# The first expert product in three single passes over high and low parts

### Which function is being tuned?

```python
h = jax.nn.relu(jnp.einsum('bsh,hi->bsi', x, w1[e]) + b1[e])   # 256 -> 640
h = jnp.einsum('bsi,ih->bsh', h, w2[e]) + b2[e]                # 640 -> 256
out = out + mask[..., None].astype(x.dtype) * (w_e * h)
```

### What was edited?

The transposed rows and w1 are each kept as a rounded high part (type float32r) and a low part, the rest. ScalarE makes the high parts by a copy, VectorE the low parts by a subtraction. Each float32 product of the first product becomes three single passes: high by high, high w1 by low rows, low w1 by high rows. The second product stays float32. ScalarE makes the high part of w1 of the next tile at the start of its turn, ahead of the Relus; VectorE makes both low parts ahead of the scaling of y. The load of w1 waits for the low part that last read its buffer, no longer for the product.

```diff
@@ -977,7 +977,10 @@
         w2_raw = [sb(f"w2_raw{p}", [128, FM, D]) for p in range(2)]
         b1_c = [sb(f"b1_c{p}", [128, FM]) for p in range(2)]
         b2_b = [sb(f"b2_b{p}", [128, D]) for p in range(2)]
-        xT = sb("xT", [128, KD, RT])
+        xT_hi = sb("xT_hi", [128, KD, RT], F32R)
+        xT_lo = sb("xT_lo", [128, KD, RT], F32R)
+        w1_hi = [sb(f"w1_hi{p}", [128, KD, FF], F32R) for p in range(2)]
+        w1_lo = [sb(f"w1_lo{p}", [128, KD, FF], F32R) for p in range(2)]
         hid = [sb(f"hid{p}", [128, FM, RT]) for p in range(2)]
         y_t = [sb(f"y_t{p}", [128, RB, D]) for p in range(OUT)]
         b2_w = [sb(f"b2_w{p}", [128, D]) for p in range(2)]
@@ -1015,7 +1018,10 @@
         b1_in = [sem(f"b1_in{p}") for p in range(2)]
         b2_in = [sem(f"b2_in{p}") for p in range(2)]
         xT_done = sem("xT_done")
+        xT_hi_ready = sem("xT_hi_ready")
         xT_ready = sem("xT_ready")
+        w1_hi_ready = sem("w1_hi_ready")
+        w1_ready = sem("w1_ready")
         h_done = sem("h_done")
         h_relu = sem("h_relu")
         slot_ready = sem("slot_ready")
@@ -1142,7 +1148,7 @@
             def load_weights(t, par):
                 expert = sp.value_load(table[0:1, bass.ds(t, 1)], min_val=0, max_val=NE - 1)
 
-                wait(sp, h_done, FM * (t - 1))
+                wait(sp, w1_ready, t - 1)
                 sp.wait_ge(always, 1)
                 sp.dma_start(w1_raw[par][:], w1[expert]).then_inc(w1_in[par], 16)
 
@@ -1191,7 +1197,13 @@
             def x_copy(t):
 
                 wait(act, h_done, FM * t)
-                act.activation(xT[:].rearrange("p k t -> p (k t)"), xT_ps[:], ACT.Copy).then_inc(xT_ready, 1)
+                act.activation(xT_hi[:].rearrange("p k t -> p (k t)"), xT_ps[:], ACT.Copy).then_inc(xT_hi_ready, 1)
+
+            def w1_high(t):
+
+                wait(act, w1_in[t % 2], 16 * (t // 2 + 1))
+                wait(act, h_done, FM * (t - 1))
+                act.activation(w1_hi[t % 2][:], w1_raw[t % 2][:], ACT.Copy).then_inc(w1_hi_ready, 1)
 
             act.wait_ge(always, 1)
             act.dma_start(results[0], zero[:, 0:1, 0:D].broadcast_to([128, TPP, D])).then_inc(res_cleared, 16)
@@ -1199,8 +1211,11 @@
             load_b2(0, 0)
             wait(act, xT_done, 1)
             x_copy(0)
+            w1_high(0)
 
             def turn(t, par, s):
+                if on(t + 1):
+                    w1_high(t + 1)
                 if on(t):
                     for c in range(FM):
 
@@ -1296,11 +1311,22 @@
                     dve.wait_ge(y_stored[(t - AHEAD) % OUT], 16 * RB * ((t - AHEAD) // OUT + 1))
                 dve.tensor_tensor(slot[t % AHEAD][:], no_slot[:], of_rows, ALU.add).then_inc(slot_ready, 1)
 
+            def low_parts(t):
+                wait(dve, w1_hi_ready, t + 1)
+                dve.tensor_tensor(w1_lo[t % 2][:], w1_raw[t % 2][:], w1_hi[t % 2][:].bitcast(F32),
+                                  ALU.subtract).then_inc(w1_ready, 1)
+                wait(dve, xT_hi_ready, t + 1)
+                dve.tensor_tensor(xT_lo[:].rearrange("p k t -> p (k t)"), xT_ps[:],
+                                  xT_hi[:].rearrange("p k t -> p (k t)").bitcast(F32),
+                                  ALU.subtract).then_inc(xT_ready, 1)
+
             places(0)
+            low_parts(0)
 
             def turn(t, par, s):
                 if on(t + 1):
                     places(t + 1)
+                    low_parts(t + 1)
                 if on(t - 1):
 
                     expert = dve.value_load(table[0:1, bass.ds(t - 1 + 2 * TILES, 1)], min_val=0, max_val=NE)
@@ -1358,14 +1384,15 @@
 
             def turn(t, par, s):
                 if on(t):
-                    wait(pe, w1_in[par], 16 * nth(s, par))
+                    wait(pe, w1_ready, t + 1)
                     wait(pe, xT_ready, t + 1)
                     for c in range(FM):
 
                         wait(pe, h_relu, FM * (t - 1) + c + 1)
                         for k in range(KD):
-                            ins = pe.matmul(h_ps[c][:, 0:RT], w1_raw[par][:, k, 128 * c:128 * c + 128], xT[:, k, :],
-                                            start=(k == 0), stop=(k == KD - 1))
+                            for p, (w, v) in enumerate(((w1_hi, xT_hi), (w1_hi, xT_lo), (w1_lo, xT_hi))):
+                                ins = pe.matmul(h_ps[c][:, 0:RT], w[par][:, k, 128 * c:128 * c + 128], v[:, k, :],
+                                                start=(k == 0 and p == 0), stop=(k == KD - 1 and p == 2))
                         ins.then_inc(h_done, 1)
                 if on(t + 1):
                     transpose_x(t + 1)
```

### Where does the old version spend its time?

How to read it: one execution, slowest core, us unless ns; L and a number is a source line. 1 busy time by engine, 2 the same in 40 slices (tenths; PEclk the granted TensorE clock), 3 DMA queues, 4 the chain that set the end, 5 groups by cost and what they waited for, 6 DMA issues and landing times. The chain is left out here.

```text
span 2522.0 us, 60661 instructions
## 1 busy us (share of the span) xinstructions
PE 2297.9 (91%) x23534; PEld 1911.4 (76%) x23534; DVE 1486.7 (59%) x3219; ACT 1166.0 (46%) x2765; POOL 740.1 (29%) x626
## 2 busy tenths in 40 slices
PE   3799999999999999999999999999999288999994
PEld 3578777877777777777777778777777177888884
DVE  4667776777777776777777777777764211111113
ACT  1255555555555555555555555555555032333331
POOL 7222232222322332222322223223300123333331
PEclk8899999999999999999999999999998599999997
DMA  4545454445444554544554455445530377777875
GB/s 119 122 121 127 122 133 123 117 119 126 121 121 116 122 131 116 125 116 122 129 127 114 117 125 125 121 114 123 131 88 14 119 206 243 217 220 221 219 219 158
DMA packets 248235, 344.88 MB, mean 137 GB/s; under 512 B 84840, under 2 KB 165068, under 8 KB 247820
## 3 DMA queue, kind: packets, MB, share of 16 engines
q1 hardware_dynamic: 217276, 304.82, 45.7%
q0 software_dynamic: 20256, 23.21, 4.9%
q10 hardware_dynamic: 10416, 12.98, 1.6%
HBM read 155.83 MB, written 42.86 MB: 79 GB/s over the span
## 5 line engine op out<-in xcount | busy, mean ns | idle before, releaser
L563 DVE TENSOR_REDUCE max_part<-max_ps 100x1 f32<-100x512 f32 (+1 forms) x1536 | 989.1, 653 | 501.6 <-PE max_ps L802 416.8
L446 ACT ACTIVATE probs<-score_ps 128x400 f32<-128x400 f32 (+1 forms) x1536 | 740.2, 500 | 488.6 <-PE score_ps L786 398.6
L786 PE MATMUL score_ps<-q_stack,k_stack 97*128 97x200 f32 (+1 forms) x3072 | 653.6, 296 | 65.8 <-ACT probs L446 64.2
L802 PE MATMUL max_ps<-k_stack,q_stack 96*100 96x512 f32 (+1 forms) x1536 | 617.3, 403 | 34.4 <-DVE max_part L563 31.6
L786 PEld LDWEIGHTS score_ps<-q_stack,k_stack 97*128 97x128 f32 (+1 forms) x3072 | 495.1, 189 | 192.2 <-ACT probs L446 106.7
L849 PE MATMUL pv_ps<-probs,v_ones 128*17 128x100 f32 x12288 | 359.6, 261 | 0.6 <-ACT probs L446 0.6
L849 PEld LDWEIGHTS pv_ps<-probs,v_ones 128*17 128x17 f32 x12288 | 265.3, 101 | 95.5 <-issue 81.9
L802 PEld LDWEIGHTS max_ps<-k_stack,q_stack 96*100 96x100 f32 x1536 | 264.5, 172 | 64.5 <-DVE max_part L563 50.8
L390 POOL TENSOR_TENSOR rstd<-mv,eps 100x1 f32<-100x1 f32 x64 | 12.1, 189 | 869.1 <-DVE mv L696 462.0
L1211 ACT ACTIVATE hid<-h_ps,b_c 128x256 f32<-128x256 f32 x245 | 116.0, 473 | 309.7 <-PE h_ps L1367 304.3
L1111 POOL DMA_INDIRECT results_by_token<-y_t,slot x98 | 152.6, 1557 | 343.1 <-DVE y_t L1318 180.6
(11 more groups left out here) (187 smaller groups left out, 2579.7 us busy)
## 6 DMA issues: line engine op xcount, KB each, us to landing
k_stack<-k_hi SPq DMA_DIRECT2D x512, 128.0 KB, 2.4
w_raw<-in_w SPq DMA_DIRECT2D x98, 640.0 KB, 6.0
ctx_raw<-in_ctxT SPq DMA_DIRECT2D x64, 512.0 KB, 4.2
k_stack<-k_lo SPq DMA_DIRECT2D x256, 128.0 KB, 2.4
k_stack<-k_hi SPq DMA_DIRECT2D x256, 105.0 KB
ctx_raw<-in_ctxT SPq DMA_DIRECT2D x32, 420.0 KB, 3.7
k_stack<-k_lo SPq DMA_DIRECT2D x128, 105.0 KB
x_t<-rows_by_expert SPq DMA_DIRECT2D x49, 269.0 KB, 4.9
```

Of the source, the lines that this page charges most:

```text
L446: act.activation(probs[0:tw, n % PROBS, :], score_ps[n % 2][0:tw, 0:UH * SQ], ACT.Exp, scale=SCALE).then_inc(exp_done, 1)
L563: dve.tensor_reduce(max_part[b % 2][:, h, j:j + 1], max_ps[m % 2][0:SQ, 0:CW[j]], AX.X, ALU.max).then_inc(max_read, 1)
L786: ins = pe.matmul(score_ps[n % 2][0:TW[i], 2 * SQ * p:2 * SQ * (p + 1)], k_stack[b % 2][:, 2 * u + p, 128 * i:128 * i + TW[i]], q_stack[b ...
L802: pe.matmul(max_ps[m % 2][0:SQ, 0:CW[j]], q_stack[b % 3][0:96, h // 2, SQ * (h % 2):SQ * (h % 2) + SQ], k_stack[b % 2][0:96, h // 2, k0[j] ...
```

### What were the times without the change?

| | |
|---|---|
| median of three runs | 2516.18 us |
| the profiled execution's own time | 2523.75 us |
| its span | 2522.0 us |
| mean granted TensorE clock | 0.943 of full speed |
| TensorE busy | 2297.9 us (91%) |
| VectorE busy | 1486.7 us (59%) |
| ScalarE busy | 1166.0 us (46%) |
| GpSimd busy | 740.1 us (29%) |

### What happened to the run time?

New time over old: 1.0451, so slower.

| | before | after |
|---|---|---|
| median, ten runs each | 2519.14 us (2507.98 to 2527.55) | 2629.74 us (2625.39 to 2642.83) |
| ratio, 95% interval | | 1.0451 (1.0427 to 1.0474) |
| the profiled execution's own time | 2523.75 us | 2636.53 us |
| its span | 2522.0 us | 2634.8 us |
| mean granted TensorE clock | 0.943 | 0.919 |

What follows compares the result with a forecast made beforehand. Prediction: the expert stage becomes bound by w1's late load and conversions, not TensorE; 8.45 plus 14.0 us make 22.5 per two tiles, 11.2 a tile against 9.07, about 105 us more over 49 tiles: 2622 us, 2585 to 2685 in 8 of 10.

Steps and rivals of the forecast that it cites:

- a path through the load of w1 that repeats every two tiles: Expert stage: h of tile t+2 starts 22.5 us after h of t, 11.2 us a tile against 9.07, about 105 us more.
- The gain of the passes: First product on TensorE: thirty single passes take about 3.6 us against about 4.35, 0.75 us a tile, 37 over 49 tiles.
- the clock's term: TensorE idle a quarter of the time in the expert stage: its clock may fall after gaps, which adds a little; no figure.
- TensorE's own turn ahead of the issue: Expert stage: tile t's turn on TensorE ends 8.45 us after h of tile t began; the path to h of t+2 starts there.
- What follows the turn: From the end of tile t's turn on TensorE to h of tile t+2: issue through handovers, summed to 14.0 us.
- The issue: SyncE's queue: w1 of tile t+2 is issued 2.5 us after the end of the second product that w2 ahead waits for.
- the high part of w1: ScalarE, between w1's landing and the five Relus: 1.25 us for 1280 elements, estimated from 0.60 for 512 and 0.47 for 256.
- the rows' low part: VectorE, between the copy of the rows and h of tile t+2: 0.75 us, estimated from the copy's size.
- The landing: Load of w1 of tile t+2: lands 6.0 us after its issue by SyncE.
- The five Relus: ScalarE, tile t+1, behind w1's high part and ahead of the copy of rows: 2.6 us with gaps.
- The copy: ScalarE, copy of tile t+2's rows behind the five Relus: 0.6 us.
- The strongest way to the other side: w1's load is early enough that conversions hide behind TensorE's work: 0.75 us a tile gained, about 2480 us; chance of faster 0.05.

### Why was the prediction right in direction and size, and what it mis-sized?

The forecast was 2622 us; the kernel took 2629.74 us, against 2519.14 us before. The forecast put 105 us on the expert stage for a path through the load of w1 that repeats every two tiles; the trace shows that path and 121 us. So the mechanism was right, and the closeness of the total is in part luck: misses to both sides offset each other, and the stage began 7 us earlier in the profiled execution after.

**The main cause is the late load of w1.** The change puts two conversions between w1's landing and the first product, but leaves the issue of the load where it stood, in SyncE's queue behind w2 of the tile before, which waits for a second product. That place was just early enough for a load that TensorE reads directly. Now ScalarE waits for it in each turn, 293 us in a stretch of 440 us, and TensorE stands still 4 to 5 us (up to 6.8) ahead of every second first product, 85.5 us in the same stretch, a fifth of it where a quarter was forecast. With w1 issued one turn earlier, and all added work left in place, eight executions took 2491 to 2577 us, each at least some 53 us less. What remained there was a second queue of the same kind: VectorE makes the low parts behind the slots of the next tile (the places that its results are added to), which wait for an earlier tile's scatter to land in HBM. With the low parts put first as well, the kernel took 2482.49 us, 1.4% under the kernel before. So the two places in queues, SyncE's and VectorE's, cost 147 us together: the whole loss, and the gain that the passes would have brought. VectorE's order was not changed alone, so how the 147 us divide between the two is known only from one side: the earlier issue alone brought 53 to 139 us.

**The added work is not the cause.** With the thirty passes replaced by the plain float32 product and the conversions and waits kept, the kernel took 2652.71 us, more than with the passes. Putting ScalarE's high part of w1 behind the Relus instead of ahead of them changed nothing for the better (2647.22 us). And the kernel of 2482.49 us has every conversion and every pass in place.

**The gain of the passes, forecast at 0.75 us a tile or 37 us in all, was right within a tenth.** Where nothing stalls the turns went from 9.07 to 8.35 us, 0.72 less, and the 48 turns from 444.6 to 411.1 us, 34 us less. The ten float32 products took 4.32 us and the thirty single passes 3.58, so 0.43 us for a product and 0.119 for a pass. By the Trainium skill, FP8 and Floating Point Precision, section TensorE Precision Notes, a true float32 product takes four passes through the array. Counting passes alone, three for four, would make 3.24 us, an estimate from this page and the 4.32 us; the trace shows less gain than that, a ratio of 0.83 and not 0.75.

**The step that failed is the size of the clock's term.** The prediction said that the clock may fall after gaps and "adds a little", and took 8.45 us for TensorE's own turn ahead of the issue. It took 10.8 us (2214.44 to 2225.28), because h behind the stall ran at the lower level of the clock, 1.2 GHz, for most of its passes: 6.1 us and not 3.6. That is 2.4 us for each pair of tiles, on the path, 58 us over 24 pairs. Filling the stall with nine other products brought the clock back to 0.98 or more and the time to 2613.26 us, 16 us less or about a sixth of the loss. This is no full measure of the term: in about every second pair the filling products themselves then lay on the chain, and in the others the load landed later (6.8 to 8.4 us).

**What follows the turn was put too high, and this hid the miss.** 14.0 us were forecast from the end of the second product to the start of h, 12.4 were measured (2225.28 to 2237.67). The issue (2.5), the high part of w1 (1.25 against 1.27) and the rows' low part (0.75 against 0.69) were right, and VectorE's low part of w1 ran beside the Relus at no cost, as forecast. The 1.25 was given as an estimate from 0.60 us for 512 elements and 0.47 for 256, but a straight line through these two makes 0.99, so that term was right by luck. The landing, forecast at 6.0, was 5.4 here; over the stalls of the stage it was 5.2 to 8.1, in the mean 6.0. The forecast's figure was a median over the loads of w1 and w2 together, which in this kernel is 4.1, so it too fitted by luck. The five Relus were forecast at 2.6 us and took 1.9: all five groups lay ready, and the five together take less than five times the 0.47 us that one took alone. The copy took 0.5 us instead of 0.6. So two tiles were forecast at 22.5 us and took 23.2 in this place, 23.8 in the mean of the stage.

**The strongest way to the other side was named rightly, with its price, but only half of its condition.** The prediction gave 2480 us for a load that is early enough. An early load alone isn't enough: with it the times were 2491 to 2577 us. It also takes the low parts ahead of VectorE's wait for the scatter. With both the time was 2482.49 us.

### What carries over to other kernels?

When a conversion is put between a load and its reader, the load's issue has to move ahead by as much as the conversion and everything queued ahead of it take; look up what the issue stands behind in its own queue, as that wait sets when the transfer starts. Then check each engine that converts for waits ahead of the conversion in its program order that have nothing to do with it. When you price a stall of TensorE of several us like the 4.4 us here, add the work behind it at the lower clock, if that work is itself on the chain. And when you fill a stall with idle work, look whether the filling has become the chain.

### What did the runs show of the hardware?

GpSimd's issue of a scatter took 1.55 us in the kernel before, at most 1.68. In the kernel with w1 issued earlier and the low parts put first, the 50 issues that overlap no low part of w1 on VectorE took 1.55 or 1.56 us, and the 48 that overlap one 2.24 us in the median and up to 2.80. One of each:

```profile
2199.16 1.49 DVE L1323 TENSOR_TENSOR w_lo<-w_raw,w_hi 128x1280 fp32r<-128x1280 f32 x1 [1.61 <-ACT w_hi L1213]
2199.47 2.60 POOL L1117 DMA_INDIRECT results_by_token<-y_t,slot  x1 [4.31 <-DMA results_by_token<-y_t,slot]
...
2202.38 1.55 POOL L1117 DMA_INDIRECT results_by_token<-y_t,slot  x1 [0.31 <-issue]
```

That this is a shared access to SBUF was not isolated. The Trainium skill, GPSIMD Engine Reference, section Key points, says that GpSimd shares its SBUF interfaces with VectorE and contends with instructions that have two inputs in SBUF. The subtraction has two such inputs, and that the issues are longer only beside it agrees.

The load of w1 (640 KB) on the chain landed in 5.2 to 8.4 us. Twice a chain that was shortened in one place met a later landing: with ScalarE's high part moved behind the Relus 0.9 us were saved behind the landing, and the landing took 1.0 us more in the mean (7.0 for 6.0); with the filled stall it took 6.8 to 8.4. What in the traffic makes it so was not isolated.
